# A selective-scan block with experts on eight cores: Softplus as one ScalarE function, sums and carries placed one by one, all side stages at new slots

## The chip, the cores and the metric

The kernel runs on all 8 cores of one Trainium2 chip, each core on one sequence of the batch. The metric is the device time in microseconds (us) of the slowest core. Lower is better. Before the change it is 361.69 us, the median of 3 runs (360.91 to 361.75).

## The reference

For each of 8 sequences x of 1024 tokens with 256 features:

```python
xn = layernorm(x)
# mamba: DI = 512 channels, DS = 16 states, convolution over DC = 4 tokens, DTR = 16
xz = xn @ in_proj_w.T;  xs, z = split(xz)
xs = silu(causal_conv(xs) + conv_b)
x_dbl = xs @ x_proj_w.T                      # dt_r (16), B (16), C (16)
dt = softplus(dt_r @ dt_proj_w.T + dt_proj_b)
dA = exp(dt * A);  dBx = dt * B * xs         # A = -exp(A_log), per channel and state
h_t = dA_t * h_(t-1) + dBx_t;  y_t = sum_n h_t[:, n] * C_t[n]
y = (y + D * xs) * silu(z)
h = ln(y @ out_proj_w.T + xn, ln1)
h = ln(leaky(h @ ffn_w1.T + b1) @ ffn_w2.T + b2 + h, ln2)
# experts: 8, all computed, top 2 gated
gates = top2_softmax(cos(xn, centroids) + xn @ w_route.T)
m = sum_e gates_e * (gelu(xn @ w1_e + b1_e) @ w2_e + b2_e)
out = x + h + m
```

Everything is in 32-bit floats.

## The kernel before

A core holds its 1024 tokens as 8 tiles of 128. For the recurrence they are cut into three pieces of 2, 4 and 2 tiles (`EDGES`, widths 256, 512 and 256). The 512 channels are 4 blocks `g` of 128 partitions, and there are 16 states `n`. One scan instruction of VectorE (line 878) runs the recurrence of one state and one channel block over one piece. There are 3 x 16 x 4 = 192 scans, and scan `s` has `g = s % 4`; four scans of one state are a group `q = s // 4`.

For a scan ScalarE makes the decay `dA = exp(dt * nega)` (`make_dA`, line 1108), GpSimd makes `bu = (dt * xs) * B` (`make_bu`, line 1349), and SyncE fetches the row of B, broadcast to all partitions, from DRAM (`spread_b`, line 481). When the four scans of a group are done, TensorE transposes their result tile by tile into one of two PSUM banks `hT` (`turn`, line 564), and VectorE multiplies by the state's C and adds into `y` (`add_up`, line 881): the "sum" in what follows. There are 128 transposes and 128 sums. Transpose `i` waits for sum `i - 2`, which frees its bank, and a scan waits for the transposes of the group three before it, whose rows it overwrites. GpSimd keeps the last column of each group for the next piece (`keep`, line 1360), the carry.

All else is side work, in streams per engine: the norm of x, the in-projection, the taps of the convolution (line 921), silu, the x and dt projections, softplus (`soft`, line 1143, then a max and add on VectorE, lines 951 and 971), z and its silu, the out projection (`project_out`, line 706) and its addition (line 1006), the two norms and the feed-forward layers, and the experts (line 813 on), whose rows of gates come back from DRAM, broadcast, as `grow` (line 553).

The order is written out by hand through the table `SLOT` (lines 31 to 98). Each engine walks through slots -64 to 319 (`weave`, line 465). At slot `s` it issues the instructions of `main` (the scan `s`, the transposes and sums that belong to it, dA some scans ahead, bu 4 slots ahead), and then each stream's pieces whose due time lies below `s + 1`, the earliest first. A stream's due time never goes back: a piece with a smaller value than the one before it comes right behind it. So SLOT sets the order within each engine's queue, and semaphores set the time. Two places matter: the opening (`fill`, one unbroken block on each engine at slot -64, with `begin` on ScalarE), and the windows of ScalarE, in which it makes up to 1024 columns of dA ahead into two extra tiles `own` and then changes its function table for silu or Gelu and back (`window`, line 1124; Gelu and the silu of z in `experts`, line 1333 on, and `gates`, line 1241). dA runs 5, 3 and 5 scans ahead in the three pieces (`AHEAD`, line 377).

Of the kernel before, what the change touches and what calls it, by code (L numbers as in the profile page):

```python
# [22 lines left out]
P = 128  # L23
# [7 lines left out]
SLOT = {  # L31
    "pe_turn_x": ((2.99, -9.48), (46.05,)),
    "pe_in": ((-2.97, -7, 6, 6.01), (59.03, 63)),
    "pe_x": ((19.5, 20.01, 16.02, 25.98), (81.51, 81, 78.52, 77.51)),
    "pe_dt": ((27, 30.49, 34, 36), (83.44, 85.95)),
    "pe_skip": ((40.5, 46.01, 47.04, 51.01), (88.99, 89.48)),
    "pe_turn_c": ((33.04,), (91.5,)),
    "pe_z": ((-3.98, 6.01, 7.05, 11.06, 89.07, 90.1, 92.58, 94.07),),
    "pe_turn_y": ((67, 68.01), (131.51, 132.51, 136.98, 139.5)),
    "pe_out": ((71.03,), (134.48, 131.49)),  # L40
    "pe_turn_h": ((76.53,), (150, 153)),
    "pe_f1": ((78.5, 80.01), (155, 156.5, 162.53, 167.5)),
    "pe_f2": ((84.99, 87.99), (170.03, 174.49, 178.49, 182.98)),
    "pe_cent": ((11.96,),),
    "pe_route": ((-7.45,), (99.01,)),
    "pe_m1": ((2.03, 14, 26.01, 28, 34.01, 38.01, 42.51, 46.51), (100, 102, 104.03, 106.01, 108.01, 110.01, 112.98, 114.01)),
    "pe_gate": ((47.5,), (115.98,)),
    "pe_m2": ((73, 74.02, 75.01, 79.02, 83.03, 89.53, 95.54, 97.54), (150, 160, 169.98, 177, 186.5, 185.03, 176.02, 190)),
    "act_turn_x": ((-5.96, -6.51), (48.47,)),
    "act_in": ((-0.48, 1.02, 4.53, 6.05), (61.52, 63.04)),  # L50
    "act_begin": ((-24.98,),),
    "act_silu": ((14.45,), (79.96,)),
    "act_skip": ((13, 18.5, 19.5, 21.52), (78, 73, 76.45, 80.94)),
    "act_keep": ((21.55,), (76.59,)),
    "act_dt": ((24.5, 30, 34, 38.5), (84.03, 87.53)),
    "act_soft": ((37.01, 40.01), (63.51,)),
    "act_yin": ((40.01, 41, 44.01, 47), (72.04, 82.05)),
    "act_z": ((4.01, 6, 8, 11.49, 87.99, 89.5, 92.52, 101.53),),
    "act_yT": ((68.52, 64), (132, 123.5, 125.5, 127.54)),
    "act_norm1": ((75.57,), (146.97, 143.96)),  # L60
# [52 lines left out]
class Stream:  # L113
# [6 lines left out]
    def go(self):  # L120
        self.due = max(self.due, next(self.pieces, NEVER))

def build_block(nc: bass.Bass, x, win, wconv, bconv, wx, wdt, alog, dvec, wout, fb2, ln1_rows, f1, fb1, f2,
# [85 lines left out]
    with ctx:  # L210
# [224 lines left out]
        def dt_ready(k, g):  # L435

            return (s_dt if k else s_dt0, soft_of(k, g) + 1)
# [1135 lines left out]
```

## Time and profile before

| | before |
|---|---|
| median of the runs | 361.69 us |
| own time of the profiled execution (span of its slowest core) | 361.6 us |
| span of the other cores | 350.4 to 359.8 us |
| VectorE busy | 295.7 us (82%) |
| TensorE busy (matmul) | 292.9 us (81%) |
| GpSimd busy | 220.3 us (61%) |
| ScalarE busy | 202.2 us (56%) |

The profile is of one execution, on its slowest core. The share of an engine is a mean over stages; in some of them the two busiest engines are full and in others both wait. TensorE's granted clock is given as a share of full speed.

### The profile page before, as it was taken

The page shows a single profiled execution, that of the slowest core. Times are in us where ns is not written, and L with a number is a line of the kernel's source. Part 1 is how long each engine was busy: PE and PEld are TensorE (multiplying, and loading weights), DVE is VectorE, ACT ScalarE, POOL GpSimd, SP SyncE. Part 2 cuts the span into 40 slices and gives each one's busy share as a digit, 9 for nine tenths or more (in the row PEclk, how much of TensorE's full clock was granted, in tenths as well). Part 3 has the DMA queues.
Part 4 walks back from the last instruction along what each step waited for, and adds up shares of the span by engine and source line. Part 5 has one row for each costly group of instructions (what it writes and reads, how often), then busy time and mean ns, then how long its engine had stood idle before and what let it go on. Part 6 is the DMA issues. An engine that isn't in the chain of part 4 may idle for free.

```text
span 361.6 us, 4004 instructions; the slowest of 8 cores (350.4 to 361.6 us)
## 1 busy us (share of the span) xinstructions
PE 292.9 (81%) x1238; PEld 206.9 (57%) x1238; DVE 295.7 (82%) x469; ACT 202.2 (56%) x360; POOL 220.3 (61%) x192
## 2 busy tenths in 40 slices
PE   5975988999635599999998999554597599999774
PEld 4642453555424478879667454333475465988663
DVE  2666959898938899997999899997656999999524
ACT  1588549789994543785563455587215466433131
POOL 4139524865678893937398478774887655644211
PEclk9999968888856668888887788655568589999889
DMA  6821684111235400023012031207342111100100
GB/s 147 239 60 25 175 242 116 32 31 29 55 109 104 115 23 7 2 63 56 2 29 75 12 60 29 76 1 76 84 70 49 27 37 29 25 2 0 58 2 29
DMA packets 16005, 21.69 MB, mean 60 GB/s; under 512 B 2728, under 2 KB 10576, under 8 KB 15728
## 3 DMA queue, kind: packets, MB, share of 16 engines
q1 hardware_dynamic: 15984, 21.44, 25.4%
q8 instruction: 10, 0.16, 0.2%
q14 instruction: 11, 0.09, 0.1%
HBM read 20.29 MB, written 1.15 MB: 59 GB/s over the span
## 4 chain that ended last, share of the span: by engine, by line
PE 45%; DVE 21%; ACT 13%; issue 13%; POOL 4%; DMA 3%; POOLq 0%; SPq 0%; DVEq 0%
DVE hrows L878 10%; PE hT L571 9%; PE moe_ps L858 6%; DVE y L891 6%; PE moe_ps L837 4%; PE side_ps L708 4%; PE pre_ps L589 3%; DMA bbc<-b_rows 3%; PE side_ps L722 2%; PE side_ps L697 2%; PE pre_ps L594 2%; PE pre_ps L600 2%; PE side_ps L730 2%; ACT hid L1339 2%; POOL bu L1357 1%
## 5 line engine op out<-in xcount | busy, mean ns | idle before, releaser
L1357 POOL TENSOR_TENSOR bu<-xs,bbc 128x1024 f32<-128x1024 f32 (+2 forms) x66 | 151.1, 2295 | 33.4 <-DVE hrows L878 22.8
L1114 ACT ACTIVATE dA<-dt,nega 128x256 f32<-128x256 f32 (+1 forms) x180 | 91.5, 541 | 60.5 <-DVE hrows L878 60.2
L878 DVE TENSOR_TENSOR_SCAN hrows<-dA,carry,bu 128x256 f32<-128x256 f32 (+1 forms) x124 | 120.6, 994 | 3.6 <-ACT dA L1114 3.6
L571 PE MATMUL hT<-ident,hrows 128*128 128x128 f32 x512 | 93.7, 327 | 25.6 <-DVE y L891 13.3
L571 PEld LDWEIGHTS hT<-ident,hrows 128*128 128x128 f32 x512 | 73.1, 167 | 61.2 <-DVE hrows L878 22.5
L891 DVE SCALAR_TENSOR_TENSOR y<-hT,cT,y 128x512 f32<-128x512 f32 x128 | 93.3, 729 | 15.7 <-PE hT L571 15.5
L878 DVE TENSOR_TENSOR_SCAN hrows<-dA,bu 128x256 f32<-128x256 f32 x56 | 36.1, 675 | 9.2 <-ACT dA L1114 6.1
L837 PE MATMUL moe_ps<-xnT,m_s 128*128 128x512 f32 x64 | 39.0, 742 | 2.5 <-DVE glog L1074 1.3
L858 PE MATMUL moe_ps<-m_s,hid 128*128 128x256 f32 x128 | 33.6, 412 | 0.0
L858 PEld LDWEIGHTS moe_ps<-m_s,hid 128*128 128x128 f32 x128 | 26.2, 209 | 4.0
L1512 POOL TENSOR_TENSOR hid<-hid,grow 128x512 f32<-128x512 f32 x16 | 21.1, 1325 | 11.6 <-ACT hid L1339 6.3
L589 PE MATMUL pre_ps<-xnT,win_s 128*128 128x256 f32 (+1 forms) x28 | 13.4, 636 | 12.2 <-ACT xnT L1195 6.5
L837 PEld LDWEIGHTS moe_ps<-xnT,m_s 128*128 128x128 f32 x64 | 13.3, 230 | 14.4 <-issue 11.4
L1327 ACT ACTIVATE hid<-moe_ps,mb_s 128x512 f32<-128x512 f32 x16 | 10.9, 684 | 17.9 <-PE moe_ps L837 17.8
L697 PE MATMUL side_ps<-win_s,xnT 128*128 128x512 f32 x32 | 17.5, 675 | 0.0
L589 PEld LDWEIGHTS pre_ps<-xnT,win_s 128*128 128x128 f32 x28 | 7.5, 288 | 15.9 <-ACT xnT L1195 7.0
L708 PE MATMUL side_ps<-wout_s,yT 128*128 128x256 f32 x48 | 14.6, 472 | 0.7 <-ACT yT L1260 0.7
L1462 POOL TENSOR_TENSOR post_rs<-post_ve,mhalf 128x1 f32<-128x1 f32 x4 | 2.7, 663 | 19.7 <-DVE post_ve L1029 19.7
L1365 POOL COPY carry<-hrows 128x4 f32<-128x4 f32 x32 | 6.1, 190 | 13.6 <-DVE hrows L878 13.6
L1428 POOL TENSOR_SCALAR post_ve<-post_mv 128x2 f32<-128x2 f32 (+1 forms) x4 | 0.8, 194 | 20.7 <-DVE post_mv L993 20.7
L722 PE MATMUL side_ps<-h1T,f_s 128*128 128x256 f32 (+1 forms) x32 | 12.8, 538 | 0.6 <-ACT h1T L1282 0.3
L708 PEld LDWEIGHTS side_ps<-wout_s,yT 128*128 128x128 f32 x48 | 11.4, 244 | 3.2 <-ACT yT L1260 1.2
(202 smaller groups left out, 393.5 us busy)
## 6 DMA issues: line engine op xcount, KB each, us to landing
bbc<-b_rows SPq DMA_DIRECT2D x32, 128.0 KB, 4.0
bbc<-b_rows SPq DMA_DIRECT2D x16, 256.0 KB, 4.1
grow<-g_rows SPq DMA_DIRECT2D x16, 256.0 KB, 3.5
m_s<-in_m SPq DMA_DIRECT2D x2, 1024.0 KB, 11.5
win_s<-in_win SPq DMA_DIRECT2D x2, 512.0 KB, 6.9
f_s<-in_f SPq DMA_DIRECT2D x2, 512.0 KB, 8.6
xres<-in_x SPq DMA_DIRECT2D x1, 1024.0 KB, 12.8
out_y<-h SPq DMA_DIRECT2D x3, 256.0 KB, 2.2
```

The lines of the kernel that those rows point to most:

```text
L571: t = pe.transpose(hT[i % NHT][:, g * P:(g + 1) * P], hrows[:, (q * G + g) % (GROUPS * G), at:at + P], ident[:, :])
L589: t = pe.matmul(bank[:, i * W[k]:(i + 1) * W[k]], win_s[:, kk, g * P:(g + 1) * P], xnT[:, kk, tokens(k)], start=(kk == 0), stop=(kk == K - 1))
L697: t = pe.matmul(side_ps[:, :], xnT[:, kk, j * P:(j + 1) * P], win_s[:, kk, DI:2 * DI], start=(kk == 0), stop=(kk == K - 1))
L708: t = pe.matmul(bank[:, n * DM:(n + 1) * DM], yT[:, g, j % J * P:(j % J + 1) * P], wout_s[:, g, :], start=(g == 0), stop=(g == G - 1))
L722: t = pe.matmul(bank[:, i * W[k]:(i + 1) * W[k]], f1_s[:, kk, m * P:(m + 1) * P], h1T[:, kk, h_held(k)], start=(kk == 0), stop=(kk == K - 1))
L837: t = pe.matmul(moe_ps[:, :], m1_s[:, ex, kk, :], xnT[:, kk, m * T:(m + 1) * T], start=(kk == 0), stop=(kk == K - 1))
L858: t = pe.matmul(bank, hid[:, ex, n * P:(n + 1) * P], m2_s[:, ex, :], start=False, stop=(ex == E - 1))
L878: dve.tensor_tensor_scan(hrows[:, s % (GROUPS * G), 0:W[k]], dA_tile(s), bu_tile(i)[:, r, :], carry[:, n, g:g + 1] if k else 0.0, ALU.mult ...
L891: dve.scalar_tensor_tensor(out=y[:, j % RING, :], in0=hT[i % NHT][:, :], scalar=cT[:, j, n:n + 1], in1=y[:, j % RING, :], op0=ALU.mult, op ...
L1114: act.activation(dA_tile(s), dt[:, g, held(k)], ACT.Exp, scale=nega[:, g, n:n + 1]).then_inc(s_dA, 1)
L1357: pool.tensor_tensor(bu_tile(i), xs[:, blk, held(k)], bbc[q % NBB][:, 0:W[k]].unsqueeze(1).to_broadcast([P, n, W[k]]), ALU.mult).then_inc( ...
L1512: pool.tensor_tensor(hid[:, ex, :], hid[:, ex, :], grow[i % 2][:, :], ALU.mult).then_inc(s_mg, 1)
```

## The change

- Softplus is one ScalarE function. Abs, Exp and Ln and the max-and-add of VectorE are gone, and the tile `sp` with them. For it ScalarE changes its table to `softplus` and back. For pieces 1 and 2 it is one instruction over the whole piece, in a window with dA made ahead, as silu and Gelu have. For piece 0 the exp of A_log moves to the start, with its own table load, and A_log is loaded third.
- The opening `fill` is cut into steps with due times on each engine. The norms of pieces 1 and 2, the sign of A, the skip of piece 0 and the loads get streams or steps of their own.
- Each of the 128 sums and each of the 32 carries gets a due time of its own (`dve_sum_up`, `pool_keep`) and leaves `main`.
- In the last two pieces dA's lead grows step by step from that of the piece before.
- All values of SLOT are new.

```diff
 SLOT = {
...
-    "pe_turn_y": ((67, 68.01), (131.51, 132.51, 136.98, 139.5)),
-    "pe_out": ((71.03,), (134.48, 131.49)),
+    "pe_turn_y": ((79.51262, 81.77213), (131.53614, 132.00594, 139.14642, 127.35992)),
+    "pe_out": ((83.46575,), (134.63652, 143.589)),
...
-    "act_soft": ((37.01, 40.01), (63.51,)),
+    "act_soft": ((35.01,), (88.9,)),
...
-    "act_gelu": ((48.01,), (120.5,)),
+    "act_gelu": ((52.01,), (120.5,)),
...
-    "dve_res1": ((73.02,), (135.49, 141.01)),
+    "dve_res1": ((88.78848,), (141.11361, 149.3992)),
...
-    "dve_fin": ((80.01, 98.49), (181, 191.47)),
+    "dve_fin": ((85.815, 95.44154), (180.78972, 202.02877)),
...
-    "sp_gate": ((59.49,), (123.41,)),
-    "sp_grow": ((60, 56.01, 61.05, 63.04, 64, 67.03, 64.03, 65), (109.02, 116.48, 121.49, 122.97, 126.96, 142.47, 145.48, 147.49)),
+    "sp_gate": ((55.06851,), (121.12905,)),
+    "sp_grow": ((64.03079, 45.74875, 49.12638, -3.7599, -13.7252, 7.25526, 46.67075, 65.51796), (130.55557, 120.09194, 131.52795, 74.82283, 106.37157, 145.90798, 133.04644, 73.19686)),
...
@@
         AHEAD, AHEAD_BU = (5, 3, 5), 4
-        WINDOWS = sorted((SLOT["act_silu"][0][0], SLOT["act_silu"][1][0], *SLOT["act_gelu"][0], *SLOT["act_gelu"][1]))
+        WINDOWS = sorted(at for name in ("act_silu", "act_soft", "act_gelu") for of_piece in SLOT[name] for at in of_piece)
+
+        def ahead(s):
+
+            k, n = divmod(s, STEPS)
+            return min(AHEAD[k], AHEAD[k - 1] + n // 2) if k else AHEAD[0]
@@
                 if 0 <= slot < TOTAL:
                     scan(slot)
-                if slot - 1 in TURN_AT:
-                    add_up(TURN_AT[slot - 1])
+
+            def sums():
+                for i, at in enumerate(at for of_piece in SLOT["dve_sum_up"] for at in of_piece):
+                    yield at
+                    add_up(i)
@@
-                for i, gs in enumerate(SOFT[0]):
-                    blk = blocks(gs)
-                    w.wait_ge(s_sp, 3 * i + 3)
-                    dve.scalar_tensor_tensor(out=dt[:, blk, held(0)], in0=halves(dt_bank[i], W[0])[:, 0:len(gs), :], scalar=0.0,
-                                             in1=sp_tile(gs, 0), op0=ALU.max, op1=ALU.add).then_inc(s_dt0, 1)
@@
-            def soft(n, gs, k, raw):
-
-                part = sp_tile(gs, k)
-                act.activation(part, raw, ACT.Abs).then_inc(s_sp, 1)
-                w.wait_ge(s_sp, 3 * n + 1)
-                act.activation(part, part, ACT.Exp, scale=-1.0).then_inc(s_sp, 1)
-                w.wait_ge(s_sp, 3 * n + 2)
-                act.activation(part, part, ACT.Ln, bias=1.0).then_inc(s_sp, 1)
@@
+                act.preload_act_table_set("softplus")
+                yield next(at)
                 w.wait_ge(s_xpmm, 1)
                 w.wait_ge(s_ms, N_MS)
                 keep_x(0, x_bank)
-                w.wait_ge(s_wfirst, N_WFIRST)
-                act.activation(nega[:, :, :], nega[:, :, :], ACT.Exp).then_inc(s_neg, 1)
                 for i, gs in enumerate(SOFT[0]):
+                    yield next(at)
                     w.wait_ge(s_dtmm, i + 1)
-                    soft(i, gs, 0, halves(dt_bank[i], W[0])[:, 0:len(gs), :])
+                    act.activation(dt[:, blocks(gs), held(0)], halves(dt_bank[i], W[0])[:, 0:len(gs), :], ACT.Softplus).then_inc(s_dt0, 1)
+                act.preload_act_table_set("natural_log_exp_and_others")
@@
+                    at = SLOT["act_soft"][k - 1][0]
+                    yield at
+                    window(at)
+                    w.wait_ge(s_dtraw, rounds_before(k + 1) - rounds_before(1))
+                    act.activation(dt[:, :, held(k)], dt[:, :, held(k)], ACT.Softplus).then_inc(s_dt, 1)
+                    act.preload_act_table_set("natural_log_exp_and_others")
@@
-                if slot > 0 and slot % G == 1 and slot // G - 1 < LAST * DS and slot >= G:
-                    keep(slot // G - 1)
+
+            def carries():
+                for k in range(LAST):
+                    for n, at in enumerate(SLOT["pool_keep"][k]):
+                        yield at
+                        keep(k * DS + n)
```

## Rows read from the trace of the kernel before

**Rows 1.** Spans and clocks by core: span, mean granted TensorE clock.

```profile
core 3: 361.6 us, clock 0.796
core 5: 350.4 us, clock 0.839
```

**Rows 2.** Busy time by stretch: length, busy per engine (instructions), clock, DMA share, GB/s.

```profile
337.00:361.60 24.60, 16.93 (x84) 14.65 (x84) 8.27 (x24) 5.10 (x14) 2.65 (x4) 0.86 0.06 22
```

**Rows 3.** The same view, the middle in eight stretches (PE, PEld, DVE, ACT, POOL).

```profile
32.00:95.00 63.00, 56.68 (x206) 30.78 (x206) 55.78 (x95) 48.17 (x90) 38.71 (x34) 0.82 0.37 93
95.00:115.00 20.00, 8.94 (x39) 6.70 (x37) 13.31 (x24) 16.91 (x23) 13.81 (x11) 0.65 0.50 115
115.00:135.00 20.00, 14.28 (x53) 11.85 (x54) 18.61 (x23) 9.27 (x15) 18.70 (x13) 0.60 0.24 64
135.00:195.00 60.00, 60.00 (x281) 47.39 (x280) 55.93 (x70) 33.80 (x54) 38.37 (x35) 0.81 0.14 31
195.00:235.00 40.00, 33.49 (x128) 19.13 (x128) 38.79 (x51) 19.91 (x32) 28.54 (x23) 0.76 0.21 48
235.00:255.00 20.00, 11.34 (x42) 7.40 (x42) 18.16 (x21) 16.09 (x19) 11.87 (x9) 0.50 0.45 58
255.00:275.00 20.00, 15.14 (x64) 11.90 (x63) 10.71 (x18) 5.38 (x12) 17.41 (x13) 0.64 0.31 62
275.00:337.00 62.00, 52.45 (x266) 41.36 (x264) 59.41 (x104) 28.55 (x63) 36.43 (x25) 0.90 0.10 24
sum 305.00, PE 252.31 PEld 176.51 DVE 270.71 ACT 178.08 POOL 203.84; mean PE 31.54 PEld 22.06 DVE 33.84 ACT 22.26 POOL 25.48
```

**Rows 4.** Waits by line (total us, times, longest), and one PE wait's timeline row.

```profile
DVE y L891 <- PE hT L571: 15.5, 16, 3.4
PE hT L571 <- DVE y L891: 13.3, 18, 2.6
232.91 1.11 PE L571 MATMUL hT<-ident,hrows 128*128 128x128 f32 x4 [1.04 <-DVE y L891]
```

**Rows 5.** Groups by line and shape: xcount | busy us, mean ns | idle before.

```profile
L1148 ACT ACTIVATE sp<-sp 128x1024 f32<-128x1024 f32 x3 | 3.2, 1058 | 0.1
L1207 ACT ACTIVATE xs<-xs 128x2048 f32<-128x2048 f32 x1 | 1.9, 1911 | 0.0
L971 DVE SCALAR_TENSOR_TENSOR dt<-dt,sp 128x1024 f32<-128x1024 f32 x3 | 3.6, 1213 | 1.4 <-ACT sp L1150 1.4
```

**Rows 6.** Timeline of DVE near 99 us: start, us, instruction, xcount.

```profile
98.44 1.26 DVE L878 TENSOR_TENSOR_SCAN hrows<-own,bu 128x256 f32<-128x256 f32 x2
99.62 0.72 DVE L891 SCALAR_TENSOR_TENSOR y<-hT,cT,y 128x512 f32<-128x512 f32 x1
100.26 1.26 DVE L878 TENSOR_TENSOR_SCAN hrows<-own,bu 128x256 f32<-128x256 f32 x2
```

**Rows 7.** Timeline of ACT in its first Gelu window, and of DVE behind it.

```profile
94.97 1.70 ACT L1114 ACTIVATE own<-dt,nega 128x256 f32<-128x256 f32 x4
96.69 1.28 ACT L1339 ACT_TABLE_LOAD   x1
97.98 3.71 ACT L1339 ACTIVATE hid<-hid 128x2048 f32<-128x2048 f32 x2
106.23 0.60 ACT L1195 ACTIVATE xnT<-pre_ps 128x512 f32<-128x512 f32 x1
107.62 1.27 DVE L878 TENSOR_TENSOR_SCAN hrows<-dA,bu 128x256 f32<-128x256 f32 x2 [5.46 <-ACT dA L1114]
```

**Rows 8.** Timeline of SyncE's queue, GpSimd and DVE, 231 to 270 us.

```profile
231.25 13.68 SPq L553 DMA_DIRECT2D grow<-g_rows  x4
254.29 2.36 POOL L1357 TENSOR_TENSOR bu<-xs,bbc 128x1024 f32<-128x1024 f32 x1 [4.35 <-DMA bbc<-b_rows]
269.25 0.69 DVE L1006 TENSOR_TENSOR h<-side_ps,xn 128x512 f32<-128x512 f32 x1 [4.12 <-PE side_ps L708]
```

**Rows 9.** Timeline at the end of the opening.

```profile
27.42 1.98 PE L589 MATMUL pre_ps<-xnT,win_s 128*128 128x512 f32 x4 [0.74 <-ACT xnT L1195]
29.65 1.30 DVE L878 TENSOR_TENSOR_SCAN hrows<-dA,bu 128x256 f32<-128x256 f32 x2 [2.34 <-POOL bu L1357]
```

## What I expect of the change

> **What bounds the kernel now.** I read the clocks and spans of the eight cores first. Core 3 is the slowest with 361.6 us, core 5 the fastest with 350.4, and their granted TensorE clocks are 0.796 and 0.839 [rows 1]: the work is the same on each, so TensorE's speed is worth some part of the 11 us between them. The profiled execution's own time is its slowest span, 361.6; the median of the runs shown is 361.69, and the sum below is made against 361.6.
>
> Then the busy time by stage. There are three parts: an opening to 32 us in which no scan or few run, the scans from 32 to 337, and a closing of 24.6 us [rows 2]. In the middle VectorE is busy 270.7 of 305 us and TensorE 252.3 [rows 3]. VectorE's idle 34.3 us lies unevenly [rows 3]: 7.2 in 32 to 95, 6.7 in 95 to 115, 1.4 in 115 to 135, 4.1 in 135 to 195, 1.2 in 195 to 235, 1.8 in 235 to 255, 9.3 in 255 to 275 and 2.6 in 275 to 337. Only in 135 to 195 is TensorE busy throughout. So the middle is VectorE's time plus holes, and each hole has its own cause. The largest by line are 15.5 us in 16 waits of a sum (line 891) for its transposes (line 571) [rows 4], the wait of a scan for its decay factor dA in 95 to 115 [rows 7] and the wait for the out projection in 255 to 275 [rows 8]. In the other direction TensorE waits 13.3 us, 18 times, for a sum to free one of the two hT banks [rows 4].
>
> **The change, part by part.** The order of each engine's queue follows from the due times in SLOT, so I laid both versions out slot by slot (scan s stands at slot s; scans 0 to 63 are 256 wide, 64 to 127 are 512, 128 to 191 are 256).
>
> *Softplus.* Per later piece ScalarE did 3 passes (Abs, Exp, Ln) over 2048 or 1024 columns, in groups of 1024 columns at 1.058 us each, and VectorE a max-and-add of 1.213 us per group [rows 5]. There are 3 such groups. VectorE loses 3 x 1.213 = 3.6 us of the middle for good; VectorE is what the middle consists of, so I count it in full. ScalarE loses 9 passes (9.5 us) and gains one pass of 2048 (1.91, the silu of that width [rows 5]) and one of 1024 (1.06), and 4 table loads at 1.28 [rows 7], 5.1 us: about 1.4 us less in all. The trace has no Softplus; its nearest rows are the single-function passes just named, and the upper bound is the three passes together (no gain of ScalarE time, 5 us more in windows). I take the single pass. The loads cost nothing where enough dA lie ahead. The softplus window at slot 35 makes 4 dA for own (1.70), load 1.28, pass 1.91, load 1.28 and a pair of dA 0.87: 7.0 us. Ahead of VectorE stand then up to 9 scans (0.59 each, start to start) and 5 sums (0.64) [rows 6]: 8.5 us. No wait. At slot 88 the window is 1.32 + 1.28 + 1.06 + 1.28 + 0.69 = 5.6 us against 5 scans at 1.19 or more. No wait. If the cover were gone, each would cost VectorE its whole 4 to 5 us.
>
> The Trainium skill (ScalarE: Activation LUTs, "What ACT_TABLE_LOAD costs") says that a load is about 1283 ns but that a drain of about 1380 ns comes with every switch to another set, 2.66 us together. In the chain of instructions around 97 us here the Gelu starts at 97.98, behind a load of 1.28 us that began at 96.69 [rows 7], so the trace agrees with the load and shows no drain. By the page's figure the first softplus window would be 2.8 us longer and leave a wait of about 1.3 us, and the one load added between silu and the dt chain in the opening would cost 1.4 us more: a time of about 347 in place of mine.
>
> *The wait behind the first Gelu window (95 to 115).* At 94.97 ScalarE makes 4 dA for own, loads, does two Gelu halves, loads, silu of gz, loads, a copy of xnT at 106.23, and only then dA; VectorE stands still for 5.46 us until 107.62 [rows 7]. When it began, ScalarE was some 3 scans ahead, not 5: it was busy 48.2 of the 63 us before, with the six softplus passes of 1024 among them. In the changed order the window comes at slot 52, without the xnT copy: 1.70 + 1.28 + 3.71 + 1.28 + 1.91 + 1.28 + 0.87 = 12.0 us. VectorE has scans 53 to 61 and sums 22 to 29 for it, which are held back to stand there: 9 x 0.59 + 8 x 0.64 + 0.2 = 10.6 us with the full lead, 8.9 with the lead of before. The wait left is 1.4 to 3.1; I take 2.0, and 0.7 of the stage's smaller waits stay: 6.7 to 2.7, 4.0 won. The second Gelu window (235 to 255, 1.8 us of wait) has scans 121 to 125 and ten sums ahead of it, about 12.7 us, against 12.1: 1.5 won.
>
> *The change-over to the last piece (255 to 275).* SyncE issues four grow loads over 13.7 us from 231.25 on, each behind a multiplication on GpSimd, and the next broadcast of B stands behind them; bu starts late, at 254.29; y x gz stands behind it on GpSimd, turn_y behind that on TensorE, and the hT transposes behind turn_y. VectorE waits 3.4 us for a transpose, the longest of [rows 4], and then 4.12 for the out projection [rows 8]. In the new order the four grow loads are due at 130.6 and 131.5, behind the broadcasts of slots 124 and 128; the first sums of the last piece are held until slot 135, and the two additions of the out projection move from 135.5 and 141 to 141.1 and 149.4. I followed GpSimd (bu 2.36 [rows 8], 512-wide products about 1.27) from scan 121: y x gz ends about 7.5 us after scan 127, TensorE has turned y, projected out (16 matmuls of 256 columns, about 5 at the low clock by the four 512-wide ones in 1.98 at the full one [rows 9]) and stands at the transposes of slot 136 some 16 us after it, and VectorE has 15.5 us of scans and sums up to its own need of the first projection. The second one is late by 1. I take 2.8 for the stage with the small ones: 9.3 to 2.8, 6.5 won. Bounds: nothing won if the projection is late by as much as now, 9.3 if all fits.
>
> *Sums placed singly.* A sum stood one slot after its transposes; now 118 of the 128 stand in 49 groups of 2 to 6. In each group the first sums find their transposes done; a sum of the same group two places on needs transposes that can start only when the first has freed the bank: 1.11 us for four at the low clock [rows 4], so about 0.55 at the full one. In groups of 3 to 6 this leaves 0.1 to 0.6 us per further pair. In 32 to 95 I let 7.2 fall to 2.2 (the waits behind route and the first expert's product and behind the softplus passes go, new ones of the grouped kind come): 5.0 won. In 115 to 235, where TensorE is full for 60 us and remains so, 6.7 falls to 5.2 only: 1.5. In 275 to 337, six sums in a row at slot 153 and eight behind the last scan: 2.6 becomes 3.1, 0.5 lost.
>
> *The opening.* B of piece 0 is multiplied before the inverse norms on GpSimd, so scan 0 can start about 2.5 us before 29.65 [rows 9]. But z1 now stands ahead of turn_x on TensorE, and four dA ahead of the xnT copies on ScalarE, so the in-projection begins near 29.2 and not at 27.42, and taps and dA 4, 5 follow it. Scan 5 comes at about 38.3 where it was at 37.8: 0.5 lost. Bounds: 2.5 won to 2 lost.
>
> *The closing.* The last product of the experts and its addition (0.68) now stand behind the last sums and ahead of y x gz: 0.4 of wait. Before that TensorE has nothing to do from about scan 187 on, since transpose 122 waits for sum 120 behind scan 191. Where it idles like this now, in 235 to 255, its granted clock is 0.50, the lower of its two levels (1.2 GHz of 2.4) [rows 3]; in the closing it is 0.86 [rows 2]. If the first 3 us of the closing's 16.9 us of matmuls run at 0.50, they take 3 us more, of which half is in the chain. I charge 2.0 for pipeline, addition and clock; bounds 0.4 and 5.
>
> **Sum.** Holes won 5.0 + 4.0 + 1.5 + 1.5 + 6.5 - 0.5 = 18.0; softplus on VectorE 3.6; lost 0.5 and 2.0; and 1.5 for TensorE, which has the same 252 us of work in fewer us and in places no more room: 17.6 won. 361.6 - 17.6 = **344.0 us**.
>
> **Rivals.**
> (a) *TensorE becomes the bound.* In 135 to 195 it is full at a clock of 0.81 and VectorE's gains there can't be cashed; if the side work moved to slots 75 to 110 makes the stretches next to it full as well, and half of the 18.0 comes back as waits for transposes, the time is about 353. For it: core 3 against core 5 [rows 1]. Against it: TensorE's 8.9 of 20 and 14.3 of 20 us in 95 to 135, into which the work of piece 0 is moved [rows 3].
> (b) *Slower: the held transposes block TensorE's queue.* Transpose i waits for sum i-2, and everything on TensorE stands behind it. Its waits of this kind last 0.74 us on average now, 2.6 at most [rows 4]. With 49 groups at 0.74 that is 36 us, which fits into the 52.7 us that TensorE is idle in the middle. But about 12 groups fall into the full stretch (slots 75 to 103), where nothing absorbs them: at 2.0 us each they cost 24 and the time is 368. It decides against the change from 17.6 / 12 = 1.5 us per group. Against it: the held sums stand behind scans whose transposes TensorE doesn't need yet, and the groups there are pairs.
> (c) *All holes close*: about 5 us of idle time are left and the closing costs nothing: 333.
> (d) The holes wander and nothing comes of it: 360 to 362.5.
>
> **Chances.** The forecast, 337 to 349: 0.57. (a): 0.20. (b): 0.10. (c): 0.08. (d): 0.05. About 0.3%, 1.1 us, is what a measurement of this kernel can tell. Faster 0.86, the same 0.04, slower 0.10. The range takes in (c) and (a) and leaves (b): 333 to 357.
>
> **What will show it.** VectorE's idle time in the scans near 17 us where it was 34; no line 971; the waits of line 891 for line 571 under 10 us in all and none over 2; a wait for dA behind the first Gelu of 1 to 3 us; the wait for the out projection under 2 us; scan 5 near 38 us; six more table loads than now; no more than 2 us more from the last sum to the end. The prediction is wrong if TensorE's waits for line 891 rise above 40 us, if softplus passes take more than 2.5 us for 2048 columns, or if scans wait for bu or for carries that were moved on GpSimd behind other work (keep 7 stands behind bu of slot 44 and is needed by scan 40; only four held sums cover its 2.4 us).

## The result and the profile after

The changed kernel takes 352.22 us, the median of 5 executions (348.84 to 352.7), beside 361.43 us of the kernel before in the same job (360.27 to 361.75). By the medians that is 9.2 us faster where 17.6 were forecast: the sign was right, the size about half, and 352.22 lies above the forecast's own band of 337 to 349. The ratio of the two kernels is 0.9687 with a 95% interval of 0.9615 to 0.9759; it is taken from the undisturbed executions alone, those in which neither half of the chip ran longer at a lower clock. The profiled execution took 348.84 us, its slowest span 347.0. Run once more beside other kernels it took 352.75 (347.02 to 353.97).

The spans and clocks by core, slowest and fastest, which answer to [rows 1]:

```profile
core 1: 347.0 us, clock 0.914
core 7: 338.0 us, clock 0.922
```

Then busy time by stretch (length; busy time of PE, PEld, DVE, ACT, POOL; clock; DMA share; GB/s). The stretches are cut at the same work in both kernels: first scan, first scan of piece 1, first 256-wide scan of piece 2, first multiplication y x gz of the closing, end. The kernel before, core 3:

```profile
29.65:117.06 87.41, 68.19 (x249) 38.79 (x248) 72.86 (x125) 67.87 (x116) 56.76 (x48) 0.78 0.38 94
117.06:251.82 134.76, 115.36 (x489) 82.97 (x487) 126.29 (x154) 77.37 (x118) 94.88 (x75) 0.73 0.20 41
251.82:336.90 85.08, 70.23 (x336) 55.13 (x336) 73.21 (x125) 35.16 (x77) 54.55 (x37) 0.82 0.18 38
336.90:361.60 24.70, 16.93 (x84) 14.65 (x84) 8.37 (x25) 5.10 (x14) 2.65 (x4) 0.86 0.07 23
```

The changed kernel, core 1:

```profile
27.40:109.16 81.76, 60.32 (x237) 33.64 (x235) 69.98 (x118) 63.43 (x108) 52.15 (x48) 0.88 0.33 76
109.16:245.58 136.42, 102.98 (x493) 74.13 (x494) 126.54 (x159) 80.68 (x123) 106.03 (x83) 0.89 0.27 56
245.58:325.10 79.52, 65.78 (x343) 51.00 (x341) 73.71 (x126) 35.23 (x76) 52.24 (x36) 0.95 0.24 45
325.10:347.00 21.90, 14.04 (x84) 11.78 (x84) 8.42 (x25) 5.10 (x14) 2.65 (x4) 0.96 0.04 13
```

| part | before | after | won | forecast |
|---|---|---|---|---|
| opening, to the first scan | 29.65 | 27.40 | 2.25 | -0.5 |
| piece 0 | 87.41 | 81.76 | 5.65 | about 11 |
| piece 1 | 134.76 | 136.42 | -1.66 | about 4 |
| piece 2 | 85.08 | 79.52 | 5.56 | about 6 |
| closing | 24.70 | 21.90 | 2.80 | -2.0 |

The last column puts the prediction's terms into these parts: 5.0 + 4.0 + 2.4 (two softplus groups), 1.5 + 1.5 + 1.2, 6.5 - 0.5; its 1.5 for TensorE belongs to no one part. Together the three pieces won 9.55 where 21.6 less 1.5 were forecast. Length minus VectorE's busy time is its idle time: 14.6, 8.5 and 11.9 us before, 11.8, 9.9 and 5.8 after, so 7.4 us less idle time; the other 2.1 is less work.

Two things distort this table. It compares a core at a clock of 0.796 with one at 0.914, and its 14.6 us are more than the 9.2 between the medians. And in the changed kernel the experts' last product and its addition stand between the last sum and y x gz, so the table counts them to piece 2. The closing from the end of the last sum, at like clock (before, core 5; changed, core 1):

```profile
328.58:350.40 21.82, 14.04 (x84) 11.78 (x84) 8.35 (x24) 5.09 (x14) 2.66 (x4) 0.96 0.07 26
323.57:347.00 23.43, 14.91 (x89) 12.20 (x87) 9.04 (x25) 5.10 (x14) 2.65 (x4) 0.96 0.08 27
```

So the closing is 1.6 us longer, not 2.8 shorter. The other cores say the same: with this stretch at 0.96 to 0.98 it takes 21.8 us on three cores before and 23.4 to 23.5 on five after. Piece 0 at a clock of about 0.90 takes 84.9 to 85.2 us before (five cores) and 80.6 to 81.8 after, so 3 to 5 us of the table's 5.65 remain.

VectorE's and GpSimd's waits after (us in total, times, longest), and TensorE's; they answer to [rows 4]:

```profile
DVE y L924 <- PE hT L587: 8.2, 11, 2.6
DVE hrows L911 <- POOL bu L1399: 6.4, 4, 3.8
DVE hrows L911 <- ACT dA L1153: 4.6, 3, 2.4
POOL hid L1566 <- DMA grow<-g_rows: 17.1, 8, 3.9
PE hT L587 <- DVE y L924: 24.3, 30, 3.7
```

A sum now waits 8.2 us for its transposes where it waited 15.5. TensorE waits longer for the sums, 24.3 against 13.3, as it should where sums are held. What is new in size is GpSimd's wait for the grow transfers, 17.1 us in eight waits over the whole kernel.

Softplus and its table loads, by line and shape (count; busy us, mean ns; idle before), which answer to [rows 5]:

```profile
L1274 ACT ACT_TABLE_LOAD x2 | 2.6, 1283 | 0.0
L1274 ACT ACTIVATE dt<-dt 128x2048 f32<-128x2048 f32 x1 | 1.9, 1912 | 0.0
L1274 ACT ACTIVATE dt<-dt 128x1024 f32<-128x1024 f32 x1 | 1.1, 1057 | 0.0
```

The first Gelu window and what waits behind it (timeline: start, us, instruction; idle before in brackets), which answer to [rows 7]:

```profile
95.82 1.69 ACT L1153 ACTIVATE own<-dt,nega 128x256 f32<-128x256 f32 x4
97.53 1.28 ACT L1381 ACT_TABLE_LOAD   x1
98.82 3.71 ACT L1381 ACTIVATE hid<-hid 128x2048 f32<-128x2048 f32 x2
107.07 1.49 ACT L1153 ACTIVATE dA<-dt,nega 128x256 f32<-128x256 f32 x3
107.97 1.27 DVE L911 TENSOR_TENSOR_SCAN hrows<-dA,bu 128x256 f32<-128x256 f32 x2 [1.08 <-ACT dA L1153]
```

The window is 11.3 us from 95.82 to 107.07 and the wait behind it 1.08 where it was 5.46.

And the hole that piece 1 got for it, on three queues (SyncE, GpSimd, VectorE):

```profile
98.37 26.57 SPq L569 DMA_DIRECT2D grow<-g_rows  x8
106.87 2.49 POOL L1566 TENSOR_TENSOR hid<-hid,grow 128x512 f32<-128x512 f32 x2 [3.92 <-DMA grow<-g_rows]
112.81 1.27 POOL L1566 TENSOR_TENSOR hid<-hid,grow 128x512 f32<-128x512 f32 x1 [1.14 <-DMA grow<-g_rows]
115.89 1.27 POOL L1566 TENSOR_TENSOR hid<-hid,grow 128x512 f32<-128x512 f32 x1 [1.81 <-DMA grow<-g_rows]
117.12 4.65 POOL L1399 TENSOR_TENSOR bu<-xs,bbc 128x1024 f32<-128x1024 f32 x2
121.71 0.45 POOL L1407 COPY carry<-hrows 128x4 f32<-128x4 f32 x3
122.04 4.81 DVE L911 TENSOR_TENSOR_SCAN hrows<-dA,carry,bu 128x512 f32<-128x512 f32 x4 [3.43 <-POOL carry L1407]
```

GpSimd stands three times, 6.9 us in all, for a grow transfer while two bu and three carries are queued behind; the copies take 0.45 us together, and VectorE's scan waits 3.43 us for them. A bu is late by 1.42 us at 133.62 behind two more such waits. How much of this comes differs by core in the same execution: VectorE's waits for carries add up to 4.2 us on core 1, 0.2 on core 7 and none on core 6, and piece 1 takes 136.4, 131.5 and 131.6 us there.

At the change-over the out projection is no longer waited for (4.12 before [rows 8]), but M2 is:

```profile
269.97 1.26 POOL L1566 TENSOR_TENSOR hid<-hid,grow 128x512 f32<-128x512 f32 x1 [2.77 <-DMA grow<-g_rows]
271.38 1.19 PE L887 MATMUL moe_ps<-mb_s,gTf 128*128 128x256 f32 x2 [3.04 <-POOL hid L1566]
272.37 5.95 PE L891 MATMUL moe_ps<-m_s,hid 128*128 128x256 f32 x16
278.80 1.41 DVE L924 SCALAR_TENSOR_TENSOR y<-hT,cT,y 128x512 f32<-128x512 f32 x2 [2.45 <-PE hT L587]
```

The transposes stand behind 16 matmuls that wait for a product that waits for a transfer.

I call a pair low where its mean clock over the kernel is under 0.865, and take the span of its slower core. The kernel before had 141 low pairs of 200 (median 358.2 us) and 59 others (351.4); the changed kernel 10 of 44 (349.2) and 34 others (344.2). "At like clock" in what follows compares low pairs with low ones and the others with the others. By that the change is worth 9.0 and 7.2 us, so most of the 9.2 is the order of the work. It is a coarse comparison: a low pair of the changed kernel may run at 0.81 for part of the time only, and pairs near 0.865 can fall on either side. And the changed kernel has low pairs less often, which helps its median; why is open.

### The profile page after: what moved, and what is told of

It is laid out like the page before. It is cut to its first block, busy times and chain, and to the rows that moved or that the text cites. A ratio compares the mean times of both kernels' runs of the same rounds, so it can differ in the third digit from the quotient of the medians.

```text
span 347.0 us, 3986 instructions; the slowest of 8 cores (338.0 to 347.0 us)
## 1 busy us (share of the span) xinstructions
PE 263.2 (76%) x1238; PEld 184.3 (53%) x1238; DVE 291.8 (84%) x463; ACT 201.1 (58%) x353; POOL 222.1 (64%) x192
## 3 DMA queue, kind: packets, MB, share of 16 engines
HBM read 20.29 MB, written 1.15 MB: 62 GB/s over the span
## 4 chain that ended last, share of the span: by engine, by line
DVE 26%; POOL 26%; issue 19%; PE 11%; DMA 11%; ACT 4%; POOLq 0%; DVEq 0%; SPq 0%; ACTq 0%
POOL bu L1399 17%; DVE hrows L911 13%; DVE y L924 8%; DMA grow<-g_rows 6%; POOL hid L1566 4%; DMA bbc<-b_rows 3%; PE moe_ps L891 2%; POOL y L1495 2%; PE hT L587 2%; PE moe_ps L860 2%; POOL xs L1474 1%; DMA b_rows<-brows 1%; ACT hid L1381 1%; PE side_ps L755 1%; POOL carry L1407 1%
## 5 line engine op out<-in xcount | busy, mean ns | idle before, releaser
L911 DVE TENSOR_TENSOR_SCAN hrows<-dA,carry,bu 128x256 f32<-128x256 f32 (+1 forms) x122 | 114.7, 985 | 9.2 <-POOL carry L1407 3.4
L587 PE MATMUL hT<-ident,hrows 128*128 128x128 f32 x512 | 83.3, 301 | 45.3 <-DVE y L924 24.3
L587 PEld LDWEIGHTS hT<-ident,hrows 128*128 128x128 f32 x512 | 63.8, 154 | 77.8 <-DVE hrows L911 35.7
L924 DVE SCALAR_TENSOR_TENSOR y<-hT,cT,y 128x512 f32<-128x512 f32 x128 | 89.9, 736 | 8.9 <-PE hT L587 8.2
L911 DVE TENSOR_TENSOR_SCAN hrows<-dA,bu 128x256 f32<-128x256 f32 x52 | 32.6, 671 | 9.5 <-POOL bu L1399 4.8
L870 PE MATMUL moe_ps<-xnT,m_s 128*128 128x512 f32 x64 | 32.1, 626 | 2.1 <-ACT hid L1369 2.1
L1566 POOL TENSOR_TENSOR hid<-hid,grow 128x512 f32<-128x512 f32 x16 | 20.1, 1274 | 17.1 <-DMA grow<-g_rows 17.1
L730 PE MATMUL side_ps<-win_s,xnT 128*128 128x512 f32 x32 | 15.5, 608 | 4.1 <-ACT gz L1309 4.1
L1369 ACT ACTIVATE hid<-moe_ps,mb_s 128x512 f32<-128x512 f32 x16 | 10.9, 680 | 12.4 <-PE moe_ps L870 12.4
L1294 ACT ACTIVATE h<-h,post_mr,post_rs 128x256 f32<-128x256 f32 x12 | 6.3, 590 | 11.0 <-POOL post_mr L1487 11.0
L763 PE MATMUL side_ps<-f_s,yT 128*128 128x256 f32 x48 | 11.7, 386 | 1.3 <-DVE h L1052 1.2
L741 PE MATMUL side_ps<-wout_s,yT 128*128 128x256 f32 x48 | 11.0, 381 | 0.2 <-ACT yT L1302 0.2
L730 PEld LDWEIGHTS side_ps<-win_s,xnT 128*128 128x128 f32 x32 | 5.4, 189 | 10.0 <-ACT gz L1309 6.0
```

The source lines that it names most:

```text
L587: t = pe.transpose(hT[i % NHT][:, g * P:(g + 1) * P], hrows[:, (q * G + g) % (GROUPS * G), at:at + P], ident[:, :])
L730: t = pe.matmul(side_ps[:, :], xnT[:, kk, j * P:(j + 1) * P], win_s[:, kk, DI:2 * DI], start=(kk == 0), stop=(kk == K - 1))
L763: pe.matmul(bank[:, n * DM:(n + 1) * DM], fT[:, m, r], f2_s[:, m, :], start=(m == 0), stop=False)
L870: t = pe.matmul(moe_ps[:, :], m1_s[:, ex, kk, :], xnT[:, kk, m * T:(m + 1) * T], start=(kk == 0), stop=(kk == K - 1))
L911: dve.tensor_tensor_scan(hrows[:, s % (GROUPS * G), 0:W[k]], dA_tile(s), bu_tile(i)[:, r, :], carry[:, n, g:g + 1] if k else 0.0, ALU.mult ...
L924: dve.scalar_tensor_tensor(out=y[:, j % RING, :], in0=hT[i % NHT][:, :], scalar=cT[:, j, n:n + 1], in1=y[:, j % RING, :], op0=ALU.mult, op ...
```

## The experiments

All of them were timed beside the kernel before, whose median was 360.6 to 363.6 us. Where the ratio is blank, too few executions were undisturbed to give one. Medians in us:

| kernel | median | range | ratio to before, 95% | low pairs, median | other pairs, median |
|---|---|---|---|---|---|
| soft_only | 366.52 | 364.93 to 368.63 | 1.0117 (1.0057 to 1.0176) | 18 of 32, 363.0 | 357.0 |
| explog_old | 359.53 | 353.97 to 363.41 | 0.9815 (0.9716 to 0.9915) | 15 of 28, 357.4 | 350.3 |
| soft_u | 368.25 | 366.67 to 370.5 | 1.0251 (1.021 to 1.0293) | 16 of 24, 364.9 | 355.6 |
| soft_m1 | 364.20 | 359.56 to 368.59 | 1.0173 (1.0005 to 1.0342) | 24 of 52, 361.5 | 354.8 |
| carries_back | 352.22 | 347.35 to 363.59 | | 4 of 24, 352.9 | 344.2 |
| grow_later | 349.22 | 347.21 to 353.19 | 0.9703 (0.9611 to 0.9796) | 9 of 24, 346.5 | 340.4 |
| explog_new | 355.74 | 354.96 to 360.48 | | 7 of 24, 353.4 | 343.6 |
| explog_gl | 351.52 | 349.29 to 355.49 | 0.9707 (0.9645 to 0.9768) | 7 of 24, 349.2 | 343.9 |
| gl_clip | 374.38 | 368.94 to 375.24 | | 14 of 24, 367.4 | 359.6 |
| gl_cent | 345.76 | 343.87 to 348.43 | 0.9576 (0.9549 to 0.9604) | 2 of 24, 345.8 | 341.5 |
| gl_stir | 344.02 | 342.65 to 346.24 | 0.9547 (0.9517 to 0.9577) | 1 of 24, 344.5 | 340.8 |
| after_again | 352.75 | 347.02 to 353.97 | 0.9713 (0.9654 to 0.9772) | 8 of 24, 348.2 | 341.2 |

### Softplus alone, in the old order

```diff
 SLOT = {            # every side stage, sum and carry where the kernel before has it
+    "act_soft": ((38.51,), (87.535,)),
...
```

> The new code with the order of the kernel before in every side stage (the sums and carries back at their old places too); only Softplus stands in for exp and ln. Theory (softplus gives back only its own VectorE work, and the rest of the gain is the layout): 3 to 5 us under the kernel before, 356.5 to 358.5. Rival (softplus carries most of the 9 us, since the held scans behind the table switches go with it): 352 to 354. Rival (softplus is hidden anyway): 361 to 362.

It was slower than the kernel before, by 1.2%: outside all three expectations. The first scan comes at 27.25 us on this core, 2.4 earlier than in [rows 9]; but over the eight cores it comes at 26.5 to 30.1 (middle 28.6), and before at 27.7 to 30.6 (middle 29.2), so the shorter chain of the opening pays about 0.6. Then the gain is lost in and after the softplus windows. The first of them, soft_only, on four engines:

```profile
84.12 1.91 ACT L1274 ACTIVATE dt<-dt 128x2048 f32<-128x2048 f32 x1
86.11 5.02 POOL L1474 TENSOR_TENSOR xs<-xs,dt 128x1024 f32<-128x1024 f32 x2 [1.68 <-ACT dt L1274]
86.27 5.42 DVE L911 TENSOR_TENSOR_SCAN hrows<-own,bu 128x256 f32<-128x256 f32 x2
87.35 0.69 ACT L1369 ACTIVATE hid<-moe_ps,mb_s 128x512 f32<-128x512 f32 x1
88.09 3.78 PE L870 MATMUL moe_ps<-xnT,m_s 128*128 128x512 f32 x4 [3.30 <-ACT hid L1369]
91.66 1.91 PE L587 MATMUL hT<-ident,hrows 128*128 128x128 f32 x8
92.76 0.75 DVE L924 SCALAR_TENSOR_TENSOR y<-hT,cT,y 128x512 f32<-128x512 f32 x1 [1.07 <-PE hT L587]
```

Two scans take 5.42 us that take 1.26 in [rows 6]. They are no wait, so no view of waits names them: they are longer while they run. The 18 scans that read own take 23.4 us here (13.3 and 10.1) and 15.9 in the changed kernel (8.6 and 7.3). I took this for the cause: such a scan reads own and bu, both in SBUF, while GpSimd multiplies out of SBUF. The Trainium skill (SBUF — State Buffer, "SBUF: two separate sides") says that a VectorE instruction with two SBUF inputs and a GpSimd instruction that reads SBUF share an exclusive lock, whichever starts first keeping it for its whole length. The rows agree: each of the two scans spans about one product of 2.5 us, and scans with dA in PSUM take their 0.67 beside the same products.

### Softplus as Exp and Ln in the loaded table

```diff
-                act.preload_act_table_set("softplus")
+                act.preload_act_table_set("natural_log_exp_and_others")
...
-                    window(at)
-                    act.activation(dt[:, :, held(k)], dt[:, :, held(k)], ACT.Softplus).then_inc(s_dt, 1)
-                    act.preload_act_table_set("natural_log_exp_and_others")
+                    act.activation(dt[:, :, held(k)], dt[:, :, held(k)], ACT.Exp).then_inc(s_ex, 1)
+                    w.wait_ge(s_ex, len(SOFT[0]) + k)
+                    act.activation(dt[:, :, held(k)], dt[:, :, held(k)], ACT.Ln, bias=1.0).then_inc(s_dt, 1)
```

> As soft_only (the new code in the order of the kernel before), but softplus as Exp and then Ln with bias 1 on ScalarE in the table that is loaded anyway, with no table switch and so no decays made ahead into the SBUF buffers own for that window. Theory (soft_only lost 8 us in VectorE's scans that read own and the B*u product, both in SBUF, while GpSimd ran its own products: 5.42 us for two scans at 86.27 where 1.27 is usual): without that window the clash goes and the saved VectorE work shows, 355.5 to 359. Rival (soft_only is slower for the new ramp of decays or the re-laid opening): 363 or more.

> The changed kernel with softplus as Exp and Ln in the loaded table, two passes for one and no table switches; the rest as changed. Theory (in the new layout own scans and GpSimd's products hardly meet, so the window costs little): within 1.5 us of the changed kernel, 350 to 353. Rival (the softplus window still costs its 4.5 us of ScalarE and what comes with it, 1.15 to 1.7 us of waits for dA): 2 to 4 us faster, 348 to 350.

> explog_new with the two expert products and carries 14 and 15 placed as in grow_later. Theory: the 3.4 us wait of VectorE for the carry at 122 us goes here too, 2 to 4 us under explog_new, 346.5 to 349.5. Rival: no difference from explog_new.

In the old order (explog_old) the kernel is 7.0 us faster than soft_only, 5.6 and 6.7 at like clock, and just above the 355.5 to 359 I gave: that is what the two softplus windows cost there, less the second passes. Against the kernel before it wins 4.1 us by the medians of its job, but only 0.8 and 1.1 at like clock; so less than the 3.6 us of VectorE's saved work is left once a second pass stands on ScalarE. In the new order (explog_new) the two-pass form is not faster than the changed kernel; its median is 3.5 us above it, at like clock 4.2 above in the low pairs and 0.6 below in the others. It misses both expectations. So by this comparison the windows cost the new order nothing beyond what the second passes cost. explog_gl is 4.2 us faster than explog_new by the median and in the low pairs (353.4 to 349.2), and not in the others (343.6 and 343.9).

### Which part of the window costs

```diff
-    "pool_u": ((44.04, 39.54), (113.98,)),
+    "pool_u": ((53.5, 53.6), (113.98,)),        # soft_u, on top of soft_only
```

> soft_only with GpSimd's two u products of piece 1 moved from right behind the softplus pass to slot 53.5, past the scans that read own. Theory (one scan there took 4.8 us because it and GpSimd's product both read two SBUF operands at once): the two scans at 86 us come back from 5.42 us to about 1.3 us, and the kernel is 3 to 5 us faster than soft_only, 361.5 to 363.5. Rival (the long scans waited for something else, or the cost is only moved): 365.5 or more, and the two scans stay above 3 us.

The clash is real, but its price in the theory fell. The two scans came down from 5.42 to 3.12 us (the bu of 85.36 still runs beside them), but the kernel got no faster in the low pairs and 1.4 us faster in the others, for VectorE then waited:

```profile
82.44 1.28 ACT L1274 ACT_TABLE_LOAD   x1
87.70 3.78 PE L870 MATMUL moe_ps<-xnT,m_s 128*128 128x512 f32 x4 [4.61 <-ACT hid L1369]
91.28 1.38 PE L587 MATMUL hT<-ident,hrows 128*128 128x128 f32 x8
92.26 0.75 DVE L924 SCALAR_TENSOR_TENSOR y<-hT,cT,y 128x512 f32<-128x512 f32 x1 [3.44 <-PE hT L587]
```

The second cause is ScalarE. From the first own decay to the end of the second load it is taken for 6.2 us, the eviction L1369 of TensorE's M1 bank stands behind, the next M1 block waits 4.61 us for it, and the transposes wait behind that. After such a pause the four matmuls take 3.78 us where they took 1.88 at 79.45; for the same block in soft_only the granted clock over 88 to 92 us is 0.50, the lower level of 1.2 GHz. In the changed kernel the transposes at 85.47 stand ahead of the M1 block at 86.80, which then waits 0.67.

```diff
-    "pe_m1": ((2.03, 14, 26.01, 28, 34.01, 38.01, 42.51, 46.51), ...   # soft_m1, on top of soft_only
+    "pe_m1": ((2.03, 14, 26.01, 28, 34.01, 36.6, 42.51, 46.51), ...
     # act_m1: the fifth from 36.99 to 35.6, the sixth from 39.51 to 38.4
```

> soft_only with one experts' M1 block of TensorE and two of ScalarE's evictions of it put ahead of the softplus window, so that the block behind it in TensorE's queue finds its PSUM bank free while ScalarE switches tables. Theory (in soft_only TensorE waits 3.30 us for that eviction, idles down to a granted clock of 0.50, takes 3.78 us for the block that takes 1.9 to 2.4 elsewhere, and the transposes behind it are late; soft_u showed that taking the clash of own scans and GpSimd away does not help as long as this stands): the wait of the M1 block under 1.5 us, and 2.5 to 5 us under soft_only, 361.5 to 364. Rival (both causes must go, as the own scans still meet GpSimd's u products): 365 or more, own scans still over 4 us for two.

The M1 block doesn't wait any more and VectorE waits for no transposes behind it (1.47 us at 80.42, though, behind the block that was moved), but the other cause still stands:

```profile
85.96 5.04 POOL L1474 TENSOR_TENSOR xs<-xs,dt 128x1024 f32<-128x1024 f32 x2 [4.37 <-ACT dt L1274]
86.55 4.99 DVE L911 TENSOR_TENSOR_SCAN hrows<-own,bu 128x256 f32<-128x256 f32 x2
```

It is 2.3 us faster than soft_only by the median, 1.5 and 2.2 at like clock, short of the 2.5 to 5 I gave. The two causes lie beside each other and end together (91.3 to 91.7 us), so each alone gives little. Both out of the way at once was not tried by moving work; explog_old, which has no window, is the nearest to it.

### GpSimd's queue

```diff
     # grow_later: carries 14 and 15 ahead of, the first two products behind, the bu of that stretch
-    "pool_mg": ((60.66771, 14.84528, 63.8981, ...
+    "pool_mg": ((62.6, 62.6, 64.9, ...
     # carries_back: pool_keep as 4(16k+n)+5, all else as changed
```

> The changed kernel with only the carries back at 4(16k+n)+5. Theory (the 3.43 us wait of VectorE for a carry at 122 us comes of the grow products that GpSimd takes, waiting for their transfers, ahead of carry 14, so old places cure it only in part): within 1.5 us of the changed kernel, 351 to 353.5. Rival (placing carries singly is what cost the missing half): 348 to 350.

> The changed kernel with the first two expert products of piece 0 on GpSimd put behind the B*u product of that stretch and carries 14 and 15 put ahead of their old places, so GpSimd waits for no transfer ahead of a carry that scan 68 needs. Theory: the 3.43 us wait goes and the kernel is 2 to 4 us faster than the changed one, 348.5 to 350.5. Rival (the hole is only moved, as VectorE is held by TensorE behind the later product): within 1 us, 351.5 to 353.

carries_back gives the median of the changed kernel to the hundredth, 352.22, which is chance, and the same for the pairs that are not low (344.2); its four low pairs stand at 352.9 where those of the changed kernel stand at 349.2: placing the carries singly does nothing that can be seen. grow_later is 3.0 us faster than either by the median; at like clock, against carries_back in the same job, 6.4 and 3.8 (the low pairs are only 4 there), and against the changed kernel 2.7 and 3.8. By the ratios to the kernel before, 0.9703 and 0.9687, the two can't be told apart, so the size of the gain is open; where it lies is shown. On the four cores whose pairs are not low piece 1 takes 131.3 to 131.7 us, where the changed kernel has 131.5 to 137.0 on its eight. VectorE doesn't wait for a carry at 122 us any more (core 7):

```profile
116.92 2.43 DVE L911 TENSOR_TENSOR_SCAN hrows<-dA,carry,bu 128x512 f32<-128x512 f32 x2
121.32 1.41 DVE L924 SCALAR_TENSOR_TENSOR y<-hT,cT,y 128x512 f32<-128x512 f32 x2 [0.68 <-PE hT L587]
124.24 2.45 DVE L911 TENSOR_TENSOR_SCAN hrows<-dA,carry,bu 128x512 f32<-128x512 f32 x2
```

The largest holes left in the middle there are 2.68 us behind the second Gelu window and 2.31 us for transposes at 61.

### Held sums

```diff
     # gl_clip, on top of grow_later: the sums of the last piece
+    at = min(at, turn_slot + 1.5)
```

> grow_later with the sums of the last piece never later than the slot after their turn. Theory (held sums block TensorE's transposes in its waits but VectorE is busy meanwhile): within 1 us of grow_later, 348.5 to 350. Rival (held transposes are what keeps the changed kernel from its forecast): 2 us or more faster, under 347.

It is 25 us slower than grow_later (21 and 19 at like clock), against theory and rival both. With the sums of the last piece back near their turn VectorE waits 31.6 us for transposes in the whole kernel (23 times), the longest at the end:

```profile
316.45 3.78 PE L763 MATMUL side_ps<-f_s,yT 128*128 128x256 f32 x8 [3.50 <-DVE h L1052]
324.02 1.23 PE L587 MATMUL hT<-ident,hrows 128*128 128x128 f32 x8
324.76 0.75 DVE L924 SCALAR_TENSOR_TENSOR y<-hT,cT,y 128x512 f32<-128x512 f32 x1 [7.11 <-PE hT L587]
```

TensorE's side work was laid out for the held sums. In this order of TensorE a sum taken early makes VectorE stand in its own queue behind side matmuls. With all sums and carries back at their old places (grouped_back) the kernel can't end: in piece 1 its engines come to wait for one another, so this order gave no time. So what the held sums of pieces 0 and 1 give or cost is not shown.

### Two better ones, and the clock

```diff
-    "dve_cent": ((1.79903, 12.86673),),
+    "dve_cent": ((3.5, 12.86673),),              # gl_cent, on top of grow_later
-        STIRS = 12
+        STIRS = 4                                # gl_stir, on top of grow_later
```

> grow_later with VectorE's scaling of the router's columns (it waited 1.52 us for GpSimd's css at 30.1 us) put two scans further back. Theory: the wait goes, but VectorE then waits for ScalarE's tap or GpSimd's B*u anyway: 0 to 1.5 us under grow_later, 347.5 to 349.5. Rival: within 0.3 us.

> grow_later with 4 instead of 12 idle transposes by which TensorE is kept busy before its first work. In pairs of cores the granted clock is 0.81 or 1.00 over most of the kernel, and which of them a pair gets is not settled. Theory (the dense opening on TensorE is what brings the 0.81 in at 12 us): fewer pairs at 0.81 than grow_later's 9 of 24, and no mean clock under 0.87; 346 to 348. Rival (it has nothing to do with the opening): the same share of pairs, 348 to 351.

> The changed kernel itself, unchanged, beside the others: 349 to 353, with 0.81 in at most a fifth of the pairs of cores as before (2 of 20). Theory (grow_later's gain is real): 2 to 4 us slower than gl_cent. Rival (it was the state of the pairs): within 1 us of it.

Beside after_again (352.75) the two take 345.76 and 344.02: 7.0 and 8.7 us faster than the changed kernel, and below the 347.5 to 349.5 and 346 to 348 that I gave. At like clock almost nothing of it is left: their pairs that are not low stand at 341.5 and 340.8, grow_later's at 340.4, and after_again's at 341.2. What differs is that they have 2 and 1 low pairs of 24, where after_again beside them has 8. The order shows in the slowest cores only: among pairs at 0.88 and above the slowest takes 345.2 us in after_again and 344.0 and 342.6 in the two. So the larger part of the 7.0 and 8.7 us goes with the clock. That the fewer idle transposes of the opening keep the pairs from being low is not shown: gl_cent keeps all 12 and is nearly as well off. What lets a pair go to 0.81 stays open. What it costs is plain within one execution, here grow_later's, where all cores do the same work:

```profile
core 2: 340.3 us, clock 0.920
core 4: 341.4 us, clock 0.915
core 6: 345.9 us, clock 0.848
core 7: 349.2 us, clock 0.844
```

## Why the prediction came out half right

*Softplus on VectorE: 3.6 won, right only without its windows.* The group is gone and the pass costs 1.912 and 1.057 us, as taken. No drain shows at a switch: the load at 97.53 ends at 98.81 and the Gelu starts at 98.82. But "the loads cost nothing where enough dA lie ahead" looked at dA alone. I asked what VectorE has queued during a window and not who else needs ScalarE in it: M1's evictions do, and through TensorE's queue the transposes; and own decays have a price of their own while GpSimd multiplies. In the old order that came to 7 us (soft_only against explog_old). In the new one VectorE's work in the scans falls by 2.1 us only; the twelve own scans of 256 columns take 769 ns each where the others of that width take 671, 1.2 us in all. And VectorE waits 1.15 us behind the window at 87.15: when the window began, at 79.82, one dA lay ahead of the four in own, where I had counted five. That the term came out no worse in that order has a reason that I had not seen: the layout keeps most of the evictions and the u products out of the window.

*First Gelu window: 4.0 forecast, 4.4 measured* (5.46 to 1.08).

*Stage 32 to 95: 5.0 forecast, nothing measured; the first step that failed, and the largest.* VectorE's holes in that work are 0.96, 0.93, 2.55, 1.68, 0.75 and 1.15 us, 8.0 in all, where they were 7.2. The holes of before went and others came: two transposes behind experts' products, a bu, a carry, a dA. I had let 5.0 go because named holes close, without laying out what the new order puts in their place. No run tests these holes one by one.

*Stage 115 to 235: 1.5 forecast, nothing measured.* The holes add up to 6.8 as before (6.7), and half of it is one place, the carry at 122.04 with 3.43 us. This is the case that I named as what would make the prediction wrong, a carry behind other GpSimd work, but with keep 7; it was keep 14. I followed GpSimd only from scan 121 on. GpSimd waits 6.9 us for the grow transfers just ahead of it (17.1 in the whole kernel), and I had priced these products at their 1.27 us alone. grow_later takes that wait away, and 3 us of the median with it, which is not clear of noise.

*Second Gelu window: 1.5 forecast, -0.5 measured* (1.84 to 2.36). 0.6 us of cover in my count was too close to call.

*Change-over: 6.5 forecast, about 5 measured.* The projection's wait went entirely; in its place stand 1.77 and 2.45 us at 273.63 and 278.80. Piece 2 as a whole came out at 5.56 of 6, on cores of unlike clock.

*Opening: -0.5 forecast, +2.25 to the first scan, nothing at scan 5* (37.78 where it was 37.84, forecast 38.3). The early first scan was forecast too, by about 2.5. It differs by core, 27.7 to 30.6 us before and 26.4 to 28.6 after, so one core's 2.25 is partly chance (the middles are 1.6 apart). The term was about right where it counts, at scan 5, and the 2.25 in the table is taken back within piece 0.

*Closing: -2.0 forecast, -1.6 measured at like clock* (21.82 to 23.43 us at 0.96). The wait and the addition behind the last sum are 0.92 and 0.69 us, where I had 0.4 and 0.68. The rest of my 2.0 was a fall of the clock to 0.50, and that did not come: TensorE runs at 1.00 to 335 and 0.93 behind. The table's +2.8 is a comparison of clocks: the 32 matmuls L839 take 4.0 us here and 5.7 on core 3 before (L806, at 0.83), and in gl_cent, at 0.84 over that stretch, they take 5.7 again, and VectorE's wait for the second feed-forward layer is 8.20 us in place of 6.58.

*What made the gain.* Against soft_only, which has the new code in the old order, the changed kernel is 13.8 us faster in the low pairs and 12.8 in the others. So the gain is in the order. Of its parts only the carries were tried alone (nothing) and the sums of the last piece; the others are not told apart.

*Against the rivals.* (a), TensorE as the bound: its time, about 353, came within 1 us, but by chance, for its mechanism did not: TensorE is busy 76% of the span where it was 81%, and VectorE's waits for transposes fell. (b), held sums that block: its price was counted for the wrong side. TensorE does wait 24.3 us for sums, 30 times, but VectorE's waits for transposes halve, and gl_clip shows that in this order of TensorE not to hold them in the last piece costs 25 us. (By the due times 116 sums stand in the 49 groups, not 118.) The price of 2.66 us for a table switch that the Trainium skill (ScalarE: Activation LUTs, "What ACT_TABLE_LOAD costs") gives is not what moved the time: the trace agrees with the load, 1.28 us, and shows no drain behind it.

*The signs I gave.* VectorE's idle time in the scans is 27.5 us on the profiled core, not near 17; the longest wait of a sum for its transposes is 2.6 us, not under 2. The others came: these waits are 8.2 us in all, the one behind the first Gelu 1.08, the one for the out projection gone, and there are six more table loads.

## What to carry to other kernels

A window in which one engine is taken (here 6 us of own decays, two table loads and one pass on ScalarE) is priced by everything that queues for that engine, not by the bottleneck's stock alone: look for the PSUM eviction that another engine's in-order queue stands on. A product that waits for its transfer costs its queue the transfer too, so small copies that a bottleneck engine needs (carries) go ahead of it. And when one instruction lasts longer than its kind, look at what the other engines read at that moment: no view of waits will name it.

## What the runs showed of the hardware

- Scans of 256 columns with both operands in SBUF took 2.73 and 2.76 us beside GpSimd's products, and 0.67 alone; the products were stretched as well, 5.59 us for two bu at 184.65 in soft_only where two take 4.65 to 4.70.
- The granted clock in dense stretches goes by pairs of cores (the two mean clocks of a pair were never more than 0.043 apart in 548 pairs), 0.81 or 1.00, and may change within an execution: grow_later's core 7 stands at 0.81 from about 12 to 175 us, but for its idle stretches, and at 1.00 later. Between low and other pairs of one kernel lie 4 to 10 us, as much as the change.
- After 3.3 to 4.6 us in which it waited for one eviction, TensorE took 3.78 us for four matmuls that take 1.88 at full clock; the granted clock over them was 0.50 (soft_only, 88 to 92 us).
- A table load on ScalarE took 1.283 us, and the function behind it started 0.01 us after its end.
